# The last sequence of an RWKV block: variances by token rows, table loads per half, power on GpSimd, one product on VectorE

**Profiler page.** One profiled execution on the slowest core, in us unless ns is written; L12 is line 12 of the kernel. 1 busy time (PEld: TensorE's weight loads), 2 busy tenths in 40 slices (PEclk: granted clock), 3 DMA queues, 4 the chain that ended last, 5 costly groups with the idle time before them and its releaser, 6 DMA issues.

```text
span 147.0 us, 2480 instructions
## 1 busy us (share of the span) xinstructions
PE 135.7 (92%) x876; PEld 101.8 (69%) x876; DVE 122.0 (83%) x238; ACT 77.4 (53%) x180; POOL 86.6 (59%) x94
## 2 busy tenths in 40 slices
PE   6789899999999999999999999999999997999591
PEld 5566678866784857784778785759787675668390
DVE  0358979999978999999999999677699999498942
ACT  3476385562614583547979221696844705703560
POOL 4201912899997869987293869990299716700300
PEclk9999999999999999999999999999999999999999
DMA  3999300000000000000000000002000000010202
GB/s 112 318 277 341 132 4 2 0 2 0 4 0 0 0 0 4 0 2 0 0 4 0 0 0 0 4 0 71 0 2 0 4 0 2 13 62 0 71 0 71
DMA packets 6836, 5.54 MB, mean 38 GB/s; under 512 B 1828, under 2 KB 6564, under 8 KB 6824
## 3 DMA queue, kind: packets, MB, share of 16 engines
q1 hardware_dynamic: 6528, 5.29, 11.3%
q10 hardware_dynamic: 296, 0.09, 0.3%
HBM read 4.33 MB, written 1.05 MB: 37 GB/s over the span
## 4 chain that ended last, share of the span: by engine, by line
PE 64%; POOL 10%; DVE 8%; issue 8%; ACT 5%; DMA 2%; POOLq 0%; DVEq 0%; ACTq 0%
PE pa L1229 12%; PE pc L1236 9%; PE pv L1411 7%; PE pc L1229 5%; PE pa L1317 4%; PE pv L1459 3%; POOL rec L316 3%; PE pv L1243 2%; DMA x_sb<-in_x 2%; PE pa L1297 2%; PE pa L1277 2%; PE pc L1494 2%; PE pa L1494 2%; PE pa L1285 2%; POOL xm L295 2%
## 5 line engine op out<-in xcount | busy, mean ns | idle before, releaser
L316 POOL TENSOR_TENSOR rec<-rec,r_sb 128x512 f32<-128x512 f32 x24 | 30.7, 1291 | 7.2 <-ACT r_sb L548 4.1
L295 POOL TENSOR_TENSOR xm<-xm,xa 128x512 f32<-128x512 f32 x19 | 22.4, 1189 | 15.4 <-DVE xm L835 9.9
L875 DVE TENSOR_TENSOR_SCAN rec<-decay,pv 128x512 f32<-128x512 f32 x24 | 28.9, 1210 | 0.2
L867 DVE TENSOR_TENSOR pv<-pv,k_sb 128x510 f32<-128x510 f32 x24 | 15.9, 685 | 1.8 <-ACT pv L521 1.7
L835 DVE SCALAR_TENSOR_TENSOR xm<-pa,vec_sb,sx 128x256 f32<-128x256 f32 x32 | 13.3, 472 | 0.9 <-PE pa L1317 0.9
L325 POOL TENSOR_TENSOR rec<-rec,r_sb 128x512 f32<-128x512 f32 x8 | 10.1, 1274 | 5.5 <-DVE rec L907 5.3
L1243 PE MATMUL pv<-blank 128*128 128x256 f32 x40 | 12.2, 444 | 1.1 <-POOL decay_last L351 1.1
L1411 PE MATMUL pv<-v_hi,spread_r 128*128 128x512 f32 x24 | 12.2, 508 | 0.0
L907 DVE TENSOR_TENSOR_SCAN rec<-decay_last,pv 128x256 f32<-128x256 f32 x16 | 10.0, 670 | 1.2 <-issue 1.1
L1243 PEld LDWEIGHTS pv<-blank 128*128 128x128 f32 x40 | 8.3, 222 | 3.7 <-issue 1.4
L332 POOL TENSOR_TENSOR gated<-scaled,g_sb 128x512 f32<-128x512 f32 x3 | 3.8, 1274 | 9.7 <-issue 9.7
(11 more groups left out here) (194 smaller groups left out, 331.7 us busy)
## 6 DMA issues: line engine op xcount, KB each, us to landing
out<-y_sb SPq DMA_DIRECT2D x3, 256.0 KB, 2.1
x_sb<-in_x SPq DMA_DIRECT2D x2, 256.0 KB, 4.4
x_sb<-in_x SPq DMA_DIRECT2D x1, 512.0 KB, 5.3
w_sb<-in_w SPq DMA_DIRECT2D x1, 256.0 KB, 4.3
Wv_sb<-in_Wv SPq DMA_DIRECT2D x1, 256.0 KB, 5.4
Wk_sb<-in_Wk SPq DMA_DIRECT2D x1, 256.0 KB, 5.5
Wr_sb<-in_Wr SPq DMA_DIRECT2D x1, 256.0 KB, 5.1
Wg_sb<-in_Wg SPq DMA_DIRECT2D x1, 256.0 KB, 4.4
```

What stands on the lines that cost most here:

```text
L295: nc.gpsimd.tensor_tensor(xm[j][:, n % 2], xm[j][:, n % 2], xa[:, n % 2, :, 1:L + 1], ALU.add).then_inc(xm_ready[j], 1)
L316: nc.gpsimd.tensor_tensor(rec[:, b % 2, c], rec[:, b % 2, c], r_b, ALU.mult).then_inc(p_ready, 1)
L867: nc.vector.tensor_tensor(v_c, v_c, k_b, ALU.mult).then_inc(a_ready, 1)
L875: nc.vector.tensor_tensor_scan(rec[:, b % 2, c].rearrange("p q t -> p (q t)"), decay[:, b % 2, c // G].rearrange("p q t -> p (q t)"), valu ...
```

**Starting point.**

| | before |
|---|---|
| median of 3 runs | 148.55 us (148.45 to 148.63) |
| profiled execution, its own time | 148.75 us |
| span of the profile | 147.0 us |
| TensorE matmul busy | 135.7 us (92%) |
| VectorE busy | 122.0 us (83%) |
| GpSimd busy | 86.6 us (59%) |
| ScalarE busy | 77.4 us (53%) |
| granted TensorE clock | 1.0 of full speed in every stretch |
| last sequence's second token normalisation (VectorE, line 983), first half, second half | 0.41 us, 1.38 us |
| chain that ended last, by engine | TensorE 64%, GpSimd 10%, VectorE 8%, issue 8%, ScalarE 5%, DMA 2% |

**Computes.**

```python
xa = _ln(x, ln1_w, ln1_b)
sx = concat([state[:, 1:2] - xa[:, :1], xa[:, :-1] - xa[:, 1:]], axis=1)
xxx = tanh((xa + sx * maa_x) @ maa_w1)            # five groups of 32
xm = xa[:, :, None] + sx[:, :, None] * (maa_stack + einsum('blfd,fde->blfe', xxx, maa_w2))
xk, xw, xv, xr, xg = (xm[:, :, j] for j in range(5))
w = exp(-exp(time_decay + tanh(xw @ td_w1) @ td_w2))
r, k, v, g = xr @ Wr.T, xk @ Wk.T, xv @ Wv.T, silu(xg @ Wg.T)
def step(s, (r_t, k_t, v_t, w_t)):                # per head, s is 8x8, over 256 tokens
    a = k_t[..., :, None] * v_t[..., None, :]
    out = einsum('bhi,bhij->bhj', r_t, u * a + s)
    s = a + w_t[..., :, None] * s
og = (og - mean) / sqrt(var + 1e-5) * gn_w + gn_b # over the 8 channels of each head
x1 = x + og * g @ Wo.T
xc = _ln(x1, ln2_w, ln2_b)
sx2 = concat([state[:, 0:1] - xc[:, :1], xc[:, :-1] - xc[:, 1:]], axis=1)
rr = sigmoid((xc + sx2 * ffn_maa_r) @ Wfr.T)
kk = square(relu((xc + sx2 * ffn_maa_k) @ Wfk.T))
return x1 + rr * (kk @ Wfv.T)
```

**Patch.** For all sequences the variances of the heads are now computed with tokens in rows: the squares are the stationary operand and the 128x32 matrix of means the moving one, so that a half's variances are 128x32 rather than 128x128. After square root and reciprocal a new TensorE step (`rstd_rows`) turns them back by the identity; the constant `unblock` and its load are gone. In the last sequence each half's square root is followed by a load of the tanh table, the token's reciprocal deviation is GpSimd's power instead of ScalarE's square root and VectorE's reciprocal, x1 stays in the PSUM bank of its output product, and VectorE does the last of the eight products with r. The order of the steps is new on every engine, in the earlier sequences too. Sequence 2's output product, transposes and feed-forward products now stand among the last sequence's steps, where dummies stood. The diff, cut to these; the earlier sequences' reordering is left out:

```diff
@@ -175,17 +171,21 @@
         def half(h):
             return slice(h * HB, (h + 1) * HB)
 
+        def recept_cols(h):
+            return pc[:, 0, E:2 * E] if h else pa[:, 2, 0:E]
+
+        def value_cols(h):
+            return norm_banks[h][:, E:2 * E]
+
 
         late_banks = (pa[:, 0], pc[:, 0])
         norm_banks = (pa[:, 1], pc[:, 1])
-        recept_banks = (pa[:, 2], pc[:, 0])
-        value_out_banks = (pa[:, 0], pc[:, 1])
...
@@ -341,6 +341,11 @@
                 pool.wait_ge(mean2_ready, b + 1)
                 nc.gpsimd.tensor_tensor(shift_2[:], shift_2[:], minus_one[:, 0:TILES], ALU.mult).then_inc(shift2_ready, 1)
 
+            def token_rstd_last(h):
+                pool.wait_ge(ve2_ready, LAST + h + 1)
+                nc.gpsimd.tensor_tensor(token_rstd[:, h:h + 1], token_ve[:, h:h + 1], minus_half[:, 0:1],
+                                        ALU.pow).then_inc(rstd2_ready, 1)
+
             def finish_add(b):
                 pool.wait_ge(f1_ready, b + 1)
                 nc.gpsimd.tensor_tensor(y_sb[:, b], y_sb[:, b], x1[:, b % 2], ALU.add).then_inc(y_ready, 1)
...
             product(2, 6)
             product(2, 7)
-            mixed(3, K)
-            v_low(3)
             mixed(3, R)
+            mixed(3, GT)
+            product_last(0, 0)
+            rk_product(3)
             finish_add(0)
+            product_last(1, 0)
+            product_last(2, 0)
             gate_product(2)
-            mixed(3, GT)
-            rk_product(3)
-            product_last(0, 0)
-            product_last(1, 0)
-            rstd_2(2)
-            product_last(2, 0)
             product_last(3, 0)
             product_last(0, 1)
             product_last(1, 1)
+            rstd_2(2)
+            finish_add(1)
             product_last(2, 1)
-            product_last(3, 1)
-            finish_add(1)
+            token_rstd_last(0)
+            token_rstd_last(1)
             finish_add(2)
...
@@ -567,7 +573,7 @@
 
             def head_std(b):
                 act.wait_ge(var_done, b + 1)
-                nc.scalar.activation(std_o[:], pc[:, 0, 0:TB], ACT.Sqrt, bias=eps[:]).then_inc(stdo_ready, 1)
+                nc.scalar.activation(std_o[:], pc[:, 0, 0:TILES * H].rearrange("p (t h) -> p t h", h=H), ACT.Sqrt, bias=eps[:]).then_inc(stdo_ready, 1)
 
             def scale_heads(b):
                 act.wait_ge(on_ready, b + 1)
@@ -581,11 +587,8 @@
 
             def head_std_last(h):
                 act.wait_ge(var_done, LAST + h + 1)
-                nc.scalar.activation(std_last[:, h], late_banks[h][:, 0:HB], ACT.Sqrt, bias=eps[:]).then_inc(stdo_ready, 1)
-
-            def token_std_last(h):
-                act.wait_ge(mv2_ready, TILES * LAST + h + 1)
-                nc.scalar.activation(token_std_[:, h:h + 1], mv_last[:, h, 1:2], ACT.Sqrt, bias=eps[:]).then_inc(ve2_ready, 1)
+                nc.scalar.activation(std_o[:, h], late_banks[h][:, 0:H], ACT.Sqrt, bias=eps[:]).then_inc(stdo_ready, 1)
+                load_table(ACT.Tanh)
 
             def norm2_last(h):
                 act.wait_ge(tr2_done, LAST + h + 1)
...
+            carry_out(3)
+            squares_last(0)
+            head_std_last(0)
             normalise2(2)
-            carry_out(3)
             norm2(2)
             norm2_again(2)
+            squares_last(1)
+            head_std_last(1)
             relu_(2)
-            squares_last(0)
-            gate_tanh(3)
+            norm2_last(0)
             relu_square(2)
             receptance_tanh(2)
-            load_table(ACT.Sqrt)
-            head_std_last(0)
-            squares_last(1)
-            head_std_last(1)
-            token_std_last(0)
-            token_std_last(1)
-            norm2_last(0)
-            norm2_last(1)
-            load_table(ACT.Tanh)
             relu_last(0)
             relu_square_last(0)
+            norm2_last(1)
             receptance_tanh_last(0)
             relu_last(1)
             relu_square_last(1)
...
@@ -909,6 +908,13 @@
                                                  pair_bank(u, h)[:, i * L:(i + 1) * L], 0.0,
                                                  ALU.mult, ALU.add).then_inc(scan_done, 1)
 
+            def product_last_unit():
+                dve.wait_ge(r_ready, B)
+                dve.wait_ge(scan_done, CHUNKS * LAST + 2 * unit(G - 1, 1))
+                own = rec_last[:, 1, 2 * (G - 1):2 * G].rearrange("p c q t -> p (c q) t")
+                r_b = r_sb[:, LAST % 2, HALVES - 1, half(1)].unsqueeze(1).broadcast_to([P, 2 * Q, HB])
+                nc.vector.tensor_tensor(own, own, r_b, ALU.mult).then_inc(p_late_ready, 1)
+
             def bonus_out(b):
                 dve.wait_ge(bonus_done, b + 1)
                 dve.wait_ge(v_ready, b + 1)
@@ -943,10 +949,10 @@
 
             def head_rstd_last(h):
                 dve.wait_ge(stdo_ready, LAST + h + 1)
-                nc.vector.reciprocal(late_banks[h][:, 0:HB], std_last[:, h]).then_inc(rstdl_ready, 1)
+                nc.vector.reciprocal(rstd_o[:, h], std_o[:, h]).then_inc(rstdl_ready, 1)
 
             def normalise_heads_last(h):
-                dve.wait_ge(rstdl_ready, h + 1)
+                dve.wait_ge(unblock_done, LAST + h + 1)
                 for q in range(Q):
                     nc.vector.scalar_tensor_tensor(late_banks[h][:, (q + 1) * HB:(q + 2) * HB], o_sb[:, q, half(h)],
                                                    vcol("gn_w", q), late_banks[h][:, 0:HB], ALU.mult,
@@ -963,24 +969,21 @@
 
             def residual_last(h):
                 dve.wait_ge(wo_done, LAST + h + 1)
-                dve.wait_ge(y_ready, LAST - 1)
-                nc.vector.scalar_tensor_tensor(x1[:, LAST % 2, h], late_banks[h][:, 0:E], 0.5, x_sb[:, LAST, h], ALU.mult,
+                nc.vector.scalar_tensor_tensor(late_banks[h][:, 0:E], late_banks[h][:, 0:E], 0.5, x_sb[:, LAST, h], ALU.mult,
                                                ALU.add).then_inc(x1_ready, 1)
 
             def moments_last(h):
                 dve.wait_ge(x1_ready, LAST + h + 1)
-                nc.vector.bn_stats(stats_last[:, h, :], x1[:, LAST % 2, h, :]).then_inc(stats2_ready, 1)
+                nc.vector.bn_stats(stats_last[:, h, :], late_banks[h][:, 0:E]).then_inc(stats2_ready, 1)
                 dve.wait_ge(stats2_ready, TILES * LAST + h + 1)
                 nc.vector.bn_aggr(mv_last[:, h, :], stats_last[:, h, :]).then_inc(mv2_ready, 1)
-
-            def rstd_last(h):
-                dve.wait_ge(ve2_ready, LAST + h + 1)
-                nc.vector.reciprocal(token_rstd[:, h:h + 1], token_std_[:, h:h + 1]).then_inc(rstd2_ready, 1)
+                dve.wait_ge(mv2_ready, TILES * LAST + h + 1)
+                nc.vector.tensor_scalar(token_ve[:, h:h + 1], mv_last[:, h, 1:2], EPS, None, ALU.add).then_inc(ve2_ready, 1)
 
             def normalise2_last(h):
                 dve.wait_ge(rstd2_ready, h + 1)
                 dve.wait_ge(tr2_done, LAST)
-                nc.vector.tensor_scalar(xn2[:, h, :], x1[:, LAST % 2, h, :], mv_last[:, h, 0:1], token_rstd[:, h:h + 1],
+                nc.vector.tensor_scalar(xn2[:, h, :], late_banks[h][:, 0:E], mv_last[:, h, 0:1], token_rstd[:, h:h + 1],
                                         ALU.subtract, ALU.mult).then_inc(xn2_ready, 1)
 
             def shift2_last(h):
...
             carry_in(0)
             bonus_out(3)
+            kv_last(1, 1)
             scan_last(0, 1)
-            kv_last(1, 1)
+            carry_in(1)
+            finish(1)
             wkv_last(0)
-            shift2(2)
-            carry_in(1)
-            mix2_k(2)
-            mix2_r(2)
             scan_last(1, 1)
+            residual(2)
+            moments(2)
             kv_last(2, 1)
             kv_last(3, 1)
             carry_in(2)
+            head_rstd_last(0)
             carry_in(3)
             scan_last(2, 1)
             scan_last(3, 1)
-            gate(3)
+            normalise_heads_last(0)
+            product_last_unit()
+            gate_last(0)
+            shift2(2)
             wkv_last(1)
-            head_rstd_last(0)
-            normalise_heads_last(0)
-            gate_last(0)
+            mix2_k(2)
+            mix2_r(2)
+            residual_last(0)
+            moments_last(0)
             head_rstd_last(1)
+            normalise2_last(0)
             normalise_heads_last(1)
             gate_last(1)
-            residual_last(0)
-            moments_last(0)
-            residual_last(1)
-            rstd_last(0)
-            normalise2_last(0)
-            moments_last(1)
-            finish(2)
-            rstd_last(1)
-            normalise2_last(1)
             shift2_last(0)
             mix2_k_last(0)
             mix2_r_last(0)
+            residual_last(1)
+            moments_last(1)
+            finish(2)
+            normalise2_last(1)
             shift2_last(1)
             mix2_k_last(1)
+            finish_last(0)
             mix2_r_last(1)
-            finish_last(0)
             finish_add_last(0)
```

(200 more changed lines are left out.)

176 lines of the change are left out of this document (71 added, 105 removed).

**Outcome.** The kernel now needs 1.0% less time.

The changed kernel takes 147.94 us (median of 20 executions, 146.58 to 148.39), against 148.62 us for the kernel before on the same chip (20 executions, 148.21 to 150.25). The ratio is 0.9900, 95% interval 0.9867 to 0.9934: faster by about 1%.

The account below looks back on a forecast made before the run. TensorE was taken to bound the kernel until about 125 us, then one dependent chain of about 20 us; 3.6 us saved less 1.5 added, 2.1, turns 148.55 into about 146.4 us, 8 times in 10 between 144.0 and 148.8.

Parts of the forecast that it names:

- the early reordering: Order of steps before 90 us: counted as nothing, since both engines, TensorE and VectorE, are full there.
- the pieces of the tail: After the last scans: reciprocals 1.0, normalisation 0.8, state product 0.3, table load 0.5 saved; loads 0.5, power 0.4, mixing 0.6 added.
- The heads' reciprocals: Last sequence's halves: 128x128 reciprocals of 0.95 us shrink to 32 columns; 0.5 net per half after turning back, 1.0 us saved.
- The last normalisation: Second half's token normalisation, 1.38 us beside GpSimd's addition: read from its bank, queued after that addition's start, saves 0.8 us.
- The last state product on VectorE: Tail, after the last scans: the last state product leaves GpSimd for VectorE, saving 0.3 us.
- the late tanh load: Tail: the late table load, ending after 139.9 us, no longer delays the relu, saving 0.5 us.
- the 0.5 us added for them: Tail: two more table loads of 1.28 us, mostly behind waits, cost 0.5 us.
- the strongest way to a slower kernel: Paired loads on ScalarE hold sequence 2's steps: 2.5 us more, mixing 0.6 more, no TensorE gain; 150.5 us. Slower: 0.17.
- Sequence 2's products in the tail's waits: Sequence 2's products replace dummies in the tail's waits, so TensorE reaches the last sequence sooner: 1.0 us saved.

**Why the prediction was right in its direction, and where its sum was wrong.**

Forecast were 146.4 us and a gain of 2.1, from pieces of the tail; measured were 147.94 us and a gain of 0.7, or 146.7 and about 1.9 where TensorE's clock held. **The main cause of the gain is the new order of the queues.** With the new order but the old variances, the eighth product on GpSimd and x1 in SBUF (the two dummies at the start put back), the kernel took 146.67 us; with all pieces of the change and the same dummies 146.62, against 148.3 to 148.8 us for the kernel before at full clock. Only the power on GpSimd, the pairs of table loads and the places of two output banks were never taken out of the new order. They can't have made most of the gain: of the 2.17 us between the profiled executions (148.75 us before, 146.58 with all pieces and the dummies), 1.85 are there when the last scans end, at 122.99 instead of 124.84 us. The power and the two banks come behind that, from 128.4 us on, and the first pair of loads starts at 116.2 us, when the sixth pair of the last sequence's scans had already started at 115.68 instead of 119.87 us. The cause of what is missing from the forecast gain is mostly the clock: without the two dummies 11 of 20 executions are about 1.4 us longer, and the profiled one of them lost it at the start.

That 146.7 us lies near the forecast is partly luck, since two errors cancel: the early reordering, counted as nothing, gave 0.4 to 0.8 us, and the pieces of the tail, counted as 1.1 net, gave 0.3.

- **The heads' reciprocals, shrunk from 128 columns to 32 and counted as 1.0 us: wrong.** The instruction shrank as said (0.95 to 0.34 us), but with the old 128x128 variances in the new order the kernel took no more (146.67 us). The second half's wide reciprocal stands where VectorE would wait 0.41 us for GpSimd's power, and the new form is no less work for TensorE, which is busy 135.53 us with it and 134.92 with the old one: turning back takes 0.43 us a half. A shorter instruction in front of a wait is no gain.
- **The last normalisation, slowed by GpSimd's addition and counted as 0.8 us: it shrank, but not for the reason given.** It took 0.54 us instead of 1.38. The prediction had it read x1 from its bank, queued behind that addition's start; in fact it starts 0.16 us ahead of the addition (137.22 against 137.38 us), now that no reciprocal of VectorE stands before it. Before, it started 0.04 us behind (135.92 against 135.88). With x1 in SBUF again in the new order it started 0.17 us ahead and took 0.41 us, so the bank isn't needed. The Trainium skill ("VectorE: DVE Perf Modes", section "Why PSUM operands drop a tier") says that an fp32 operand in PSUM loses the two-port mode. The trace agrees in direction: 0.54 us from the bank, 0.41 from SBUF.
- **The last state product on VectorE, counted as 0.3 us, and the late tanh load, as 0.5: no gain shown.** The run with the product on GpSimd was as fast where the clock held. The four loads of 1.28 us ended in waits, the first pair 1.3 us before ScalarE's next input, the second beside sequence 2's first feed-forward product; so the 0.5 us added for them was wrong as well, and so was the strongest way to a slower kernel, 150.5 us, which rested on the loads holding up sequence 2's steps.
- **Sequence 2's products in the tail's waits, so that TensorE reaches the last sequence sooner, 1.0 us: right, and of about its size.** It stands for the late order. With the old order on three queues up to about 65 us and the new one behind, the last scans end at 123.75 us, 1.09 sooner than before. The last sequence's projections now stand ahead of sequence 2's last steps: with the new order throughout and the clock held its first scan came 6.2 us earlier (98.4 against 104.6 us), and VectorE's idle time from 90 to 110 us fell from 4.24 to 1.26 us. Of the 6.2 us, 1.85 are left when the last scans end; steps of sequence 2 now stand among them.
- **"The reordering before 90 us I count as nothing, since both engines are full there": the step that failed.** With the old order on three queues up to about 65 us the time was 147.46 us, 0.84 more. Part of that may be the mixed order's own, since TensorE waits 0.43 us for GpSimd there as in neither whole order, but 0.4 us show without it: the very first scan starts at 23.78 us in the new order and started at 24.20 before. The engines were not full at the start: before, TensorE was busy 16.57 of the first 20 us and VectorE 11.35. From 30 to 90 us TensorE was full indeed, 59.6 of 60 us.
- **The tail, 2.6 us saved less 1.5 added: 0.3 measured.** With the clock held it takes 19.67 us from the last scans to VectorE's end instead of 19.99. What was taken out was filled by sequence 2's products. The chain of the kernel after:

```profile
129.04 1.97 PE pc L1231 x8
131.01 0.36 PE pc L1544 x8
131.37 0.02 issue
131.39 0.44 PE pa L1519 x2
131.82 1.93 PE pc L1238 x8
133.75 0.86 PE pc L1502 x4
134.62 1.89 PE pc L1238 x8
```

  The three groups of 1.97, 1.93 and 1.89 us are sequence 2's feed-forward products; the second half's output product (0.86) stands between them, and its last normalisation waits until VectorE has finished sequence 2 behind the third.
- **The clock: not in the prediction at all.** The trace of the kernel before had 1.0 everywhere, with dummies in its waits. At the start the change left TensorE 1.38 us idle between the transposes and the first mixing product; in the trace of the kernel after, the clock was then granted at half, 1.2 GHz, for over 3 us, and these products took 3.86 us where they had taken 2.12. With the two dummies back, the wait is 0.52 us and the time 146.51 to 146.70 us in all four executions. Of 21 executions of the four kernels that have these dummies, the new late order and no jam, 20 show a mean clock of 0.998 or more, and the other one fell at 126 us. The Trainium skill ("TensorE: Matmul & The Clock Gate", section "What's actually happening") says that the gate has two states, 1.2 and 2.4 GHz, and that its watch is free-running, not restarted with the kernel. The runs fit that: one program, and two groups of times. No run moved the start against the chip's watch, so that this is why the dip comes in some executions only is argued, not shown.

Open stays which steps of the late order gain its 1.1 us, since two of three mixed orders jammed where the halves meet, and where the kernel before loses some 1.5 us in 22 of its 58 executions, since its profiled one had no dip. Two runs point to its late part without showing it: with its early order on three queues and the new late order nine of nine executions kept the clock, and with the new variances in its order the one profiled dip lies at 140 us.

**What to carry to other kernels.**

In hand-ordered queues the order can be worth more than the pieces, as here: look for a stretch in which VectorE stands while TensorE works (here from 90 to 110 us), and bring the next stage's projections forward. Before an order is counted as nothing because its engines are full, look at each stretch of it, the start above all. Before a shorter instruction is counted as a gain, see what its engine does next: if it waits there, the gain is nothing. Dummies in a wait of TensorE are part of the timing: when they are removed, look at the granted clock of several executions, not of one. Judging an order by halves from two kernels is hard: two of three such mixtures jammed where the halves meet.

**What the runs showed of the hardware.**

- Behind a wait of 1.38 us the granted clock stood at 0.5 for over 3 us in the profiled execution, and 11 of 20 executions of the program show a mean clock as low as that one's; with two dummies in the wait, none of four did.
- When the clock falls is not tied to the moment at which TensorE works again. In the changed kernel it falls as work resumes (1.0 from 8 to 9 us, where TensorE does nothing, and 0.51 from 9 to 10). In the kernel before without the dummies it is at 0.50 from 8.4 us, and work resumes at 8.67; where the new early order jammed ahead of the old late one, it is at 0.50 from 72 us, in a wait that ends at 73.37. With the new variances in the old order the longest wait ends at 137.89 us, and the lower clock comes at 140.
- Of GpSimd's addition and VectorE's normalisation from SBUF the one that started later was the one slowed: the normalisation took 1.38 us when it started 0.04 us behind the addition (which took 1.26), and 0.41, as without an addition, when it started 0.17 us ahead of it (the addition then took 1.38).
- GpSimd's power took 0.56 us for one column of 128 and 0.71 for two.
